# A two-layer gated transformer block: the first loads, the PE work before them, and one tanh are put in another order

## The chip, the cores and the metric

The kernel runs on one core of a Trainium2 chip. The metric is the device time of one execution in microseconds (us); lower is better. The engines are TensorE (PE, with its weight loads as PEld), VectorE (DVE), ScalarE (ACT), GpSimd (POOL) and SyncE (SP), which here only issues DMAs. ACT issues DMAs too, on a queue of its own.

## The reference, cut to what matters

```
x  (8, 256, 512), ctx (8, 256, 512), all fp32
x = x + tanh(g_xattn[0]) * xattn0(layernorm(x), ctx, QW, Qb, KW, Kb, VW, Vb)
x = x + tanh(g_ffn[0])   * moe0(layernorm(x))         # 32 experts, top 8, rerouted
x = x + tanh(g_xattn[1]) * xattn1(layernorm(x), ctx, mask)
x = x + tanh(g_ffn[1])   * moe1(layernorm(x))         # 8 experts, top 2, plus a shared one

xattn0(X1, X2):                                       # the part that the change touches
    q = einsum('ndl,ed->nle', X1, QW) + Qb
    k = einsum('ndl,ed->nle', X2, KW) + Kb
    v = einsum('ndl,ed->nle', X2, VW) + Vb
    H = einsum('nqk,nkd->nqd', softmax(einsum('nqd,nkd->nqk', q, k)), v)
    return swapaxes(H, -1, -2)
```

## The kernel before, in words

Each engine has its own instruction stream, written by hand and held together by semaphores; nothing is reordered by a scheduler. An engine takes its instructions in the order in which they are written, so one that waits holds all behind it. The streams run through four stages: the first cross-attention (eight batches, batch 0 ahead of a loop), the sparse experts of layer 0, the second cross-attention, and the experts of layer 1. x is kept in SBUF as 16 tiles of 128 rows (`X`), two for each batch. It is loaded in four parts of 2, 4, 4 and 6 tiles (`PARTS`), all on SP's queue, with a semaphore `x_in` for each part.

The first attention does not form q and k from the two weights. The product of the query weight and the key weight is formed once and then applied to the normalised x. The function `fuse` on PE does this:
- eight transposes (L899) of the query and key weights in `W[:, 0:2]`, four into bank 4 and four into bank 5; ACT copies each bank to `WN` (L701);
- the product (L904): four matmuls of 256 columns, which the trace shows as eight records, since every fp32 matmul here stands there twice; ACT copies it to `WQK` (L703);
- the weights times the biases `WB` (L910): eight matmuls of one column;
- the product of the two biases (L913): two matmuls of one column; ACT copies bank 7 with all these vectors to `fused` (L705).

Then PE runs batch 0: `project` (L922) applies `WQK` to the normalised tiles `XL`, `shift` (L931) is 8 matmuls of one column, `values` (L939) uses the third weight `W[:, 2]` and the context `C`, and `scores` (L950) is 8 matmuls of 512 columns. `project` of batch 1 follows at once.

On ACT the stream is, in this order: three DMA issues, one square root that brings in its table, the square root over the moments of the first two tiles of x (`roots`, L666, waits for DVE), a tanh over the four gains (L676), the value bias times the first gain (`vbg`, L678), the copies of `fuse`, the evacuations of batch 0, the square root over the other 14 tiles (L666 again), the copies of `values`, and the exponentials. DVE takes the statistics of each part of x as it arrives (L1345, L1350), inverts the roots (L1354), writes the two normalised tiles of the batch (L1358) and then does the softmax. POOL builds the identity `ident` and other constants (counted by `const_ok`) and then adds `vbg` to the tiles of x (L496).

The query, key and value weights come in one transfer of 768 KB behind the first part of x; the semaphore `w_in` counts that, the biases and the gains together (3 x 16).

Of the kernel before, what the change touches and what calls it, by code (L numbers as in the profile page):

```python
# [11 lines left out]
ACT = mybir.ActivationFunctionType  # L12
AX = mybir.AxisListType

P = 128
NB, S, L = 8, 256, 512
T = NB * S // P
TB = S // P
KC = L // P
# [28 lines left out]
def flamingo_kernel(nc, x, ctx, ctx_t, mask, gains, w_qkv, b_qkv, gate0, sim, w_up, w_down,  # L48
# [11 lines left out]
    with es:  # L60
# [3 lines left out]
        def sem(name):  # L64
            return es.enter_context(nc.semaphore(name))
# [25 lines left out]
        ident = sb("ident", [P, P])  # L91
# [141 lines left out]


        x_in = [sem(f"x_in{i}") for i in range(len(PARTS))]
        w_in = sem("w_in")
        routing_in = sem("routing_in")
        ctx_in = sem("ctx_in")
        const_ok = sem("const_ok")
# [78 lines left out]
        def _(sp):  # L318
            def context(n):
                return ctx[bass.ds(n, 1), :, :].rearrange("a (j p) l -> p (a j) l", p=P)  # L320

            for q, (lo, hi) in enumerate(PARTS):
                sp.dma_start(X[:, lo:hi, :], x_v[:, lo:hi, :]).then_inc(x_in[q], 16)
                if q == 0:
                    sp.dma_start(W[:], w_qkv).then_inc(w_in, 16)
            sp.dma_start(gate0_sb[:], gate0).then_inc(routing_in, 16)
            sp.wait_ge(const_ok, 8)
            sp.dma_start(gate1_sb[:, :, 0:E1], gate1).then_inc(routing_in, 16)
# [333 lines left out]
        def _(act):  # L662
            def roots(k, lo, hi, count):

                act.wait_ge(mv_ok[k], count)
                act.activation(rstd[k][:, lo:hi, :], mv[k][:, lo:hi, 1:2], ACT.Sqrt,  # L666
                               bias=eps_t[:, 0:1]).then_inc(std_ok[k], 1)

            act.dma_start(C, ctx[bass.ds(0, 1), :, :].rearrange("a (j p) l -> p (a j) l", p=P)).then_inc(ctx_in, 16)
            act.dma_start(WB[:], b_qkv).then_inc(w_in, 16)  # L670
            act.dma_start(gain_in[:], gains.to_broadcast([P, 4])).then_inc(w_in, 16)
            act.wait_ge(const_ok, 2)
            act.activation(negmax4[:, 0:1], eps_t[:], ACT.Sqrt)
            roots(0, *PARTS[0], PARTS[0][1])
            act.wait_ge(w_in, 48)
            act.activation(gain[:], gain_in[:], ACT.Tanh).then_inc(gain_ok, 1)  # L676
            act.wait_ge(gain_ok, 1)
            act.activation(vbg[:], WB[:, 2, :], ACT.Copy, scale=gain[:, 0:1]).then_inc(vbias_ok, 1)  # L678

            def project(n):  # L680
                for j in range(TB):
                    act.wait_ge(qk_mm, at(n, 3, j + 1))
                    act.activation(qT[:, j, :], bank[j][:], ACT.Identity, bias=fused[:, 2 + j:3 + j]).then_inc(act_attn1, 1)
                act.wait_ge(qk_mm, at(n, 3, 3))
                act.activation(q_shift[:], bank[3][:, 0:QT], ACT.Identity, bias=fused[:, 4:5]).then_inc(act_attn1, 1)
# [17 lines left out]
            act.activation(WQK, bank[6][:].rearrange("p (d e) -> p d e", d=TB), ACT.Copy).then_inc(fused_ok, 1)  # L703
            act.wait_ge(fused_mm, 4)
            act.activation(fused[:], bank[7][:, 0:5], ACT.Copy).then_inc(fused_ok, 1)  # L705
            act.wait_ge(fused_ok, 4)
            project(0)
            roots(0, PARTS[0][1], T, T)
            values(0)
            exps(0)  # L710
# [181 lines left out]
        def _(pe):  # L892
            def fuse():

                for w in range(2):
                    for e in range(TB):
                        for d in range(TB):
                            at_col = e * S + d * P
                            mm = pe.transpose(bank[4 + w][:, at_col:at_col + P], W[:, w, d, e * P:(e + 1) * P], ident[:])  # L899
                    mm.then_inc(fused_mm, 1)  # L900
                pe.wait_ge(fused_ok, 2)
                for d in range(TB):
                    for e in range(TB):
                        mm = pe.matmul(bank[6][:, d * S:(d + 1) * S], WN[:, 0, e, d * P:(d + 1) * P], WN[:, 1, e, :],  # L904
                                       start=(e == 0), stop=(e == TB - 1))
                mm.then_inc(fused_mm, 1)
                for k in range(2):
                    for d in range(TB):
                        for e in range(TB):
                            pe.matmul(bank[7][:, 2 * k + d:2 * k + d + 1], WN[:, k, e, d * P:(d + 1) * P],  # L910
                                      WB[:, 1 - k, e:e + 1], start=(e == 0), stop=(e == TB - 1))
                for e in range(TB):
                    mm = pe.matmul(bank[7][:, 4:5], WB[:, 0, e:e + 1].to_broadcast([P, P]), WB[:, 1, e:e + 1],  # L913
                                   start=(e == 0), stop=(e == TB - 1))
                mm.then_inc(fused_mm, 1)

            def project(n):
# [8 lines left out]
            def shift(n):  # L926

                for j in range(QT):
                    for d in range(TB):
                        tile = XL[:, n * TB + d, j * P:(j + 1) * P]  # L930
                        mm = pe.matmul(bank[3][:, j:j + 1], tile, fused[:, d:d + 1], start=(d == 0), stop=(d == TB - 1))  # L931
                mm.then_inc(qk_mm, 1)
# [37 lines left out]
            for m in range(2):  # L970
                pe.sem_inc(hots_mm[m], 2)
            pe.wait_ge(const_ok, 7)
            pe.wait_ge(w_in, 48)
            fuse()
            pe.wait_ge(fused_ok, 4)
            pe.wait_ge(xl_ready, 2)
            project(0)
            shift(0)
            values(0)
            scores(0, True)  # L980
            for i in range(NB - 1):
# [875 lines left out]
```

## Time and profile before

| | |
|---|---|
| median of 3 runs | 1157.68 us (1152.82 to 1158.64) |
| the profiled execution, its own time | 1156.74 us |
| its span | 1155.0 us |
| busy: PE, DVE, POOL, ACT | 89%, 44%, 39%, 27% |
| mean granted PE clock | 0.93 |
| first matmul starts | 10.37 us |

The span runs from the first instruction to the last; 1.74 us of the profiled execution's own time lie around it. PE is busy for most of the span; it is idle at the very start and between about 250 and 310 us. The granted clock is given as a share of 2.4 GHz: 0.50 is the level of 1.2 GHz. A DMA's issue is a short instruction on SP or ACT, and "to landing" is the time from there until its semaphore has its full count.

### The profile page before, as it was taken

What the parts mean: (1) busy time and instruction counts of PE and PEld (TensorE: products, weight loads), DVE (VectorE), ACT (ScalarE), POOL (GpSimd) and SP (SyncE); (2) the same over time, 40 slices, a digit from 0 to 9 for tenths busy, and PEclk for the clock granted to TensorE, in tenths of its full rate; (3) what the DMA queues carried; (4) which work ended last, traced back from release to release, by engine and by line L of the source; (5) the groups of instructions that cost most, each with busy time, mean ns of one, the idle gap of its engine ahead of it and who ended that gap; (6) DMA issues with size and microseconds to landing.
All of it is one profiled execution on the core that took longest, in us unless ns stands there. A gap on an engine that the chain in (4) does not pass through costs nothing.

```text
span 1155.0 us, 17028 instructions
## 1 busy us (share of the span) xinstructions
PE 1029.3 (89%) x3930; PEld 589.0 (51%) x3931; DVE 503.9 (44%) x1340; ACT 306.3 (27%) x674; POOL 454.0 (39%) x352
## 2 busy tenths in 40 slices
PE   5999999761699999999999999569999999999995
PEld 4655656350345555555555555256544444665663
DVE  4455544769752333333333333356652320444443
ACT  3222222240142222222222222143333212222221
POOL 1100120147303554655654564354170114455653
PEclk9999999975659999999999999879989999999998
DMA  8111111220004677788788778463232023586673
GB/s 285 37 37 55 37 37 54 78 87 0 10 0 120 156 173 199 180 228 209 196 190 197 188 192 216 75 245 107 74 140 81 37 110 142 116 177 145 148 138 48
DMA packets 65473, 142.85 MB, mean 124 GB/s; under 512 B 16279, under 2 KB 16407, under 8 KB 64928
## 3 DMA queue, kind: packets, MB, share of 16 engines
q0 software_dynamic: 25984, 51.56, 23.7%
q1 hardware_dynamic: 38896, 90.36, 23.1%
q10 hardware_dynamic: 560, 0.53, 0.1%
q8 instruction: 16, 0.26, 0.1%
q14 instruction: 17, 0.14, 0.0%
HBM read 105.63 MB, written 47.51 MB: 133 GB/s over the span
## 4 chain that ended last, share of the span: by engine, by line
PE 78%; DMA 7%; DVE 4%; issue 3%; POOL 3%; ACT 2%; DVEq 1%; POOLq 1%; SPq 0%; ACTq 0%
PE bank L1180 19%; PE bank L1140 5%; PE bank L966 5%; PE bank L1301 5%; PE bank L1311 5%; PE bank L950 5%; PE bank L999 4%; PE bank L1131 4%; PE bank L1111 4%; PE bank L1145 3%; PE bank L1254 3%; PE bank L939 3%; PE bank L922 3%; PE bank L1272 2%; PE bank L1151 2%
## 5 line engine op out<-in xcount | busy, mean ns | idle before, releaser
L1180 PE MATMUL bank<-wbuf,XE 128*128 x640 | 220.7, 488 | 3.0 <-DMA wbuf<-w_up 1.8
L1180 PEld LDWEIGHTS bank<-wbuf,XE 128*128 128x128 f32 x640 | 115.2, 190 | 67.4 <-issue 3.7
L577 POOL DMA_INDIRECT x_d<-Y,si x40 | 64.1, 1602 | 83.6 <-DMA x_d<-XL,si 28.0
L1698 DVE TENSOR_TENSOR hm<-bank,sg 128x192 f32<-128x192 f32 x80 | 28.6, 357 | 153.5 <-ACT sg L816 153.5
L577 POOL DMA_INDIRECT x_d<-XL,si x40 | 64.0, 1600 | 66.6 <-DVE Y L1701 30.8
L816 ACT ACTIVATE sg<-bank 128x192 f32<-128x192 f32 x80 | 26.4, 330 | 236.8 <-PE bank L1180 236.6
L1140 PE MATMUL bank<-wbuf,hT 128*128 x160 | 82.1, 595 | 2.1 <-DMA wbuf<-w_down 1.4
L496 POOL TENSOR_TENSOR X<-X,vbg 128x512 f32 x16 | 16.7, 1061 | 148.6 <-DVE XL L1358 141.3
L777 ACT ACTIVATE XE<-bank 128x512 f32<-128x512 f32 x116 | 68.7, 592 | 20.9 <-PE bank L999 12.6
L1180 PE MATMUL bank<-cbuf,XE 128*128 x288 | 69.0, 382 | 2.8 <-ACT XE L777 2.8
L1131 PE MATMUL bank<-cbuf,hT 128*128 x144 | 68.1, 595 | 1.6 <-issue 1.6
L558 POOL DMA_INDIRECT XG<-rows_d,gi x54 | 56.8, 1052 | 24.2 <-issue 14.4
L558 POOL DMA_INDIRECT XL<-rows_d,gi x54 | 57.4, 1063 | 22.3 <-issue 15.0
L966 PE MATMUL bank<-big,qkv 128*128 128x512 f32 x128 | 58.6, 612 | 3.0 <-DVE big L1399 3.0
L1301 PE MATMUL bank<-XL,wbuf 128*128 128x512 f32 x128 | 58.0, 613 | 0.0
L1311 PE MATMUL bank<-wbuf,big 128*128 128x512 f32 x128 | 57.4, 609 | 0.3 <-DVE lg L1468 0.3
L1180 PEld LDWEIGHTS bank<-cbuf,XE 128*128 128x128 f32 x288 | 51.9, 190 | 10.3 <-issue 4.7
L950 PE MATMUL bank<-qkv 128*128 128x512 f32 x128 | 56.2, 592 | 0.0
L644 POOL TENSOR_TENSOR Y<-Y,X 128x512 f32<-128x512 f32 x16 | 21.2, 1330 | 86.2 <-ACT Y L874 86.2
L1624 DVE COPY hT<-bank 128x256 f32<-128x256 f32 x80 | 33.9, 423 | 45.7 <-PE bank L1151 44.4
L1345 DVE BATCH_NORM_STATS2 stats<-X 128x6 f32<-128x512 f32 (+1 forms) x64 | 40.1, 680 | 21.9 <-DMA X<-x_d 11.2
L1111 PE MATMUL bank<-hot_g,hot_p 128*128 128x162 f16 (+1 forms) x160 | 40.8, 431 | 9.3 <-DVE hot_p L1603 9.3
(268 smaller groups left out, 1730.8 us busy)
## 6 DMA issues: line engine op xcount, KB each, us to landing
wbuf<-w_up SPq DMA_DIRECT2D x32, 768.0 KB, 6.4
cbuf<-w SPq DMA_DIRECT2D x16, 512.0 KB, 4.8
wbuf<-w_down SPq DMA_DIRECT2D x32, 192.0 KB
wbuf<-w_down SPq DMA_DIRECT2D x32, 128.0 KB
x_d<-X SPq DMA_DIRECT2D x8, 512.0 KB, 2.8
rows_d<-XL SPq DMA_DIRECT2D x4, 1024.0 KB, 6.5
cbuf<-ctx_t SPq DMA_DIRECT2D x8, 512.0 KB, 4.0
cbuf<-ctx SPq DMA_DIRECT2D x8, 512.0 KB, 3.6
```

Of the source, the lines that this page charges most:

```text
L558: pool.indirect_dma_start(out=XG[b][:, 0:width], out_offset=None, in_=rows, in_offset=bass.IndirectOffsetOnAxis(ap=index, axis=0), bounds_ ...
L577: pool.indirect_dma_start(out=dest, out_offset=bass.IndirectOffsetOnAxis(ap=si[b][:, 0:1], axis=0), in_=Y[b][:], in_offset=None, bounds_ch ...
L777: act.activation(XE[:], bank[0][:].rearrange("p (c q) -> p c q", c=KC), ACT.Copy).then_inc(M["xe_ready"], 1)
L950: mm = pe.matmul(bank[4 + j][:], qT[:, e, j * P:(j + 1) * P], C[:, e, :], start=(e == 0), stop=(e == TB - 1))
L966: mm = pe.matmul(bank[d][:], v[:, k, d * P:(d + 1) * P], attnT[:, k, :], start=(k == 0), stop=(k == QT - 1))
L999: mm = pe.transpose(dst[:, c * P:(c + 1) * P], src[:, c * P:(c + 1) * P], ident[:])
L1111: mm = pe.matmul(bank[LIST_BANKS[m]][:, 0:G + 2], hot_p[b][:, :, k], hot_g[b][:, 0:G + 2, k], start=False, stop=False)
L1131: mm = pe.matmul(bank[3 + b][:], hT[0:size, k, :], wd(k), start=(k == 0), stop=(k == 1))
L1140: pe.matmul(bank[3 + b][:], hT[:, 2 * (b % 2), :], wd, start=True, stop=False)
L1180: mm = pe.matmul(bank[1][:, 0:width], XE[:, c, :], place(wu, e, c), start=(c == 0), stop=(c == KC - 1))
L1301: mm = pe.matmul(bank[(2, 5)[f % 2]][:], sw1_sb[:, c, f * P:(f + 1) * P], XT5[:, c, 4 * q * P:(4 * q + 4) * P], start=(c == 0), stop=(c == ...
L1311: mm = pe.matmul(bank[3 + t % 2][:], hT4[q % 2][:, f, t % 4 * P:(t % 4 + 1) * P], sw2_sb[:, f, :], start=(f == 0), stop=(f == KC - 1))
```

## The change

There are five edits.

1. The query and key weights (512 KB) are SP's first transfer, ahead of all of x. The value weight (256 KB) goes out last on ACT's queue.
2. On ACT's queue the biases and the gains go ahead of the context. `w_in` now counts the first two weights and the biases; a new semaphore `v_in` counts the gains and the value weight.
3. PE runs three matmuls of 512 columns on the identity into bank 0 as soon as `ident` is there. Nobody reads their result; `project` overwrites it.
4. In `fuse`, the product of the two biases is written ahead of the wait for the copies of the transposed weights, and not at the end.
5. On ACT the tanh goes behind the copy of `fused`, and `vbg` behind the evacuations of batch 0's `project`.

```diff
+            sp.dma_start(W[:, 0:2], w_qkv[:, 0:2]).then_inc(w_in, 16)
             for q, (lo, hi) in enumerate(PARTS):
                 sp.dma_start(X[:, lo:hi, :], x_v[:, lo:hi, :]).then_inc(x_in[q], 16)
-                if q == 0:
-                    sp.dma_start(W[:], w_qkv).then_inc(w_in, 16)
...
+            act.dma_start(WB[:], b_qkv).then_inc(w_in, 16)
+            act.dma_start(gain_in[:], gains.to_broadcast([P, 4])).then_inc(v_in, 16)
             act.dma_start(C, ctx[bass.ds(0, 1), :, :].rearrange("a (j p) l -> p (a j) l", p=P)).then_inc(ctx_in, 16)
-            act.dma_start(WB[:], b_qkv).then_inc(w_in, 16)
-            act.dma_start(gain_in[:], gains.to_broadcast([P, 4])).then_inc(w_in, 16)
+            act.dma_start(W[:, 2:3], w_qkv[:, 2:3]).then_inc(v_in, 16)
             act.wait_ge(const_ok, 2)
             act.activation(negmax4[:, 0:1], eps_t[:], ACT.Sqrt)
             roots(0, *PARTS[0], PARTS[0][1])
-            act.wait_ge(w_in, 48)
-            act.activation(gain[:], gain_in[:], ACT.Tanh).then_inc(gain_ok, 1)
-            act.wait_ge(gain_ok, 1)
-            act.activation(vbg[:], WB[:, 2, :], ACT.Copy, scale=gain[:, 0:1]).then_inc(vbias_ok, 1)
...
             act.activation(fused[:], bank[7][:, 0:5], ACT.Copy).then_inc(fused_ok, 1)
+            act.wait_ge(v_in, 32)
+            act.activation(gain[:], gain_in[:], ACT.Tanh).then_inc(gain_ok, 1)
             act.wait_ge(fused_ok, 4)
             project(0)
+            act.wait_ge(gain_ok, 1)
+            act.activation(vbg[:], WB[:, 2, :], ACT.Copy, scale=gain[:, 0:1]).then_inc(vbias_ok, 1)
             roots(0, PARTS[0][1], T, T)
...
                     mm.then_inc(fused_mm, 1)
+                for e in range(TB):
+                    pe.matmul(bank[7][:, 4:5], WB[:, 0, e:e + 1].to_broadcast([P, P]), WB[:, 1, e:e + 1],
+                              start=(e == 0), stop=(e == TB - 1))
                 pe.wait_ge(fused_ok, 2)
...
-                for e in range(TB):
-                    mm = pe.matmul(bank[7][:, 4:5], WB[:, 0, e:e + 1].to_broadcast([P, P]), WB[:, 1, e:e + 1],
-                                   start=(e == 0), stop=(e == TB - 1))
                 mm.then_inc(fused_mm, 1)
...
             pe.wait_ge(const_ok, 7)
-            pe.wait_ge(w_in, 48)
+            for k in range(3):
+                pe.matmul(bank[0][:], ident[:], ident[:].unsqueeze(1).to_broadcast([P, KC, P]), start=True, stop=True)
+            pe.wait_ge(w_in, 32)
             fuse()
             pe.wait_ge(fused_ok, 4)
             pe.wait_ge(xl_ready, 2)
             project(0)
             shift(0)
+            pe.wait_ge(v_in, 32)
             values(0)
```

The streams show it as follows. First PE, from its second instruction to batch 0's `shift`, before (`big` holds `WN`, `qkv` holds `WQK`, `bank` is PSUM):

```order
L891 UNCONDITIONAL_BRANCH [waits barrier_Pool_Activation_PE_DVE_SP_release]
L899 MATMUL bank<-ident,W 128x128 [waits w_in,const_ok]
L899 MATMUL bank<-ident,W 128x128 x7
L904 MATMUL bank<-big 128x256 [waits fused_ok]
L904 MATMUL bank<-big 128x256 x3
L910 MATMUL bank<-WB,big 128x1 x8
L913 MATMUL bank<-WB 128x1 x2
L922 MATMUL bank<-XL,qkv 128x512 [waits xl_ready,fused_ok]
L922 MATMUL bank<-XL,qkv 128x512 x3
L931 MATMUL bank<-fused,XL 128x1 x8
```

And the same place now:

```order
L891 UNCONDITIONAL_BRANCH [waits barrier_Pool_Activation_PE_DVE_SP_release]
L974 MATMUL bank<-ident 128x512 [waits const_ok]
L974 MATMUL bank<-ident 128x512 x2
L899 MATMUL bank<-ident,W 128x128 [waits w_in]
L899 MATMUL bank<-ident,W 128x128 x7
L902 MATMUL bank<-WB 128x1 x2
L907 MATMUL bank<-big 128x256 [waits fused_ok]
L907 MATMUL bank<-big 128x256 x3
L913 MATMUL bank<-WB,big 128x1 x8
L922 MATMUL bank<-XL,qkv 128x512 [waits xl_ready,fused_ok]
```

The three new matmuls stand in front, and the two of the bias product have moved from behind L910 (now L913) to the gap between the transposes and the product.

ACT, from its DMA issues to batch 0's `project`, before (`W` and `WB` are weights and biases, `rstd` is the root over x's moments):

```order
L669 DMA qkv<-ctx 128x2x512
L670 DMA WB<-b_qkv 128x6
L671 DMA gain_in<-gains 128x4
L673 ACT_TABLE_LOAD
L673 ACTIVATE negmax<-eps_t 128x1 [waits const_ok]
L666 ACTIVATE rstd<-mv,eps_t 128x2 [waits mv_ok0]
L676 ACT_TABLE_LOAD
L676 ACTIVATE gain<-gain_in 128x4 [waits w_in]
L678 ACTIVATE vbg<-WB,gain 128x2 [waits gain_ok]
L701 ACTIVATE big<-bank 128x512 [waits fused_mm] x2
L703 ACTIVATE qkv<-bank 128x512 [waits fused_mm]
L705 ACTIVATE fused<-bank 128x5 [waits fused_mm]
```

And now:

```order
L668 DMA WB<-b_qkv 128x6
L669 DMA gain_in<-gains 128x4
L670 DMA qkv<-ctx 128x2x512
L671 DMA W<-w_qkv 128x512
L673 ACT_TABLE_LOAD
L673 ACTIVATE negmax<-eps_t 128x1 [waits const_ok]
L665 ACTIVATE rstd<-mv,eps_t 128x2 [waits mv_ok0]
L697 ACTIVATE big<-bank 128x512 [waits fused_mm] x2
L699 ACTIVATE qkv<-bank 128x512 [waits fused_mm]
L701 ACTIVATE fused<-bank 128x5 [waits fused_mm]
L703 ACT_TABLE_LOAD
L703 ACTIVATE gain<-gain_in 128x4 [waits v_in]
```

The root over x's moments still stands ahead of the copies of the transposed weights; tanh and its table load stand behind the copy of `fused`.

## Rows read from the trace of the kernel before

**Rows 1.** The page: span, busy time, and the chain by engine.

```profile
span 1155.0 us, 17028 instructions
PE 1029.3 (89%) x3930; PEld 589.0 (51%) x3931; DVE 503.9 (44%) x1340; ACT 306.3 (27%) x674; POOL 454.0 (39%) x352
PE 78%; DMA 7%; DVE 4%; issue 3%; POOL 3%; ACT 2%; DVEq 1%; POOLq 1%; SPq 0%; ACTq 0%
```

**Rows 2.** Chain of waits, 0 to 60 us: start, duration, engine and line.

```profile
1.88 8.35 DMA gain_in<-gains
...
10.37 1.96 PE bank L899 x8
...
12.35 0.60 ACT big L701
...
12.99 3.78 PE bank L904 x8
16.77 1.97 PE bank L910 x16
18.74 0.46 PE bank L913 x4
...
19.45 5.40 PE bank L922 x8
...
26.98 5.38 PE bank L939 x16
32.35 6.87 PE bank L950 x16
39.22 3.43 PE bank L922 x8
...
53.06 3.45 PE bank L939 x16
```

**Rows 3.** DMA issues, 0 to 10 us: count, size, median us to landing.

```profile
X<-x SPq DMA_DIRECT2D x2, 1024.0 KB, 11.4
...
W<-w_qkv SPq DMA_DIRECT2D x1, 768.0 KB, 6.6
qkv<-ctx ACTq DMA_DIRECT2D x1, 512.0 KB, 5.0
X<-x SPq DMA_DIRECT2D x1, 512.0 KB, 4.6
```

**Rows 4.** Stretches: their bounds, length, busy PE, PEld, DVE, ACT, POOL, PEclk, DMA, GB/s.

```profile
8.00:10.00 2.00, 0.00 (x0) 0.00 (x0) 0.57 (x2) 0.64 (x1) 0.00 (x0) 1.00 0.71 202
10.00:11.00 1.00, 0.63 (x3) 0.67 (x4) 0.00 (x0) 0.50 (x2) 0.00 (x0) 1.00 1.04 406
17.30:20.60 3.30, 3.03 (x20) 2.47 (x21) 1.67 (x4) 0.28 (x2) 0.00 (x0) 1.00 1.11 337
20.70:24.00 3.30, 3.30 (x5) 1.35 (x4) 2.93 (x18) 0.69 (x1) 0.00 (x0) 0.50 1.08 272
```

**Rows 5.** Timeline, 0 to 46 us: start, duration, [idle before, releaser].

```profile
1.99 0.28 POOL L481 TENSOR_SCALAR_AFFINE_SELECT below<-below 128x128 bf16<-128x128 bf16 x1
...
5.44 1.28 DVE L1345 BATCH_NORM_STATS2 stats<-X 128x6 f32<-128x512 f32 x2 [5.32 <-DMA X<-x]
...
7.04 0.29 ACT L666 ACTIVATE rstd<-mv,eps_t 128x2 f32<-128x2 f32 x1 [3.18 <-DVE mv L1350]
7.36 1.28 ACT L676 ACT_TABLE_LOAD   x1
...
12.13 2.47 DVE L1345 BATCH_NORM_STATS2 stats<-X 128x6 f32<-128x512 f32 x4 [3.56 <-DMA X<-x]
...
22.63 1.04 DVE L1350 BATCH_NORM_AGGREGATE mv<-stats 128x2 f32<-128x6 f32 x14
...
28.76 1.00 DVE L1358 TENSOR_SCALAR XL<-X,mv,rstd 128x512 f32<-128x512 f32 x2
...
34.11 0.69 DVE L1387 TENSOR_REDUCE neg<-bank 128x1 f32<-128x512 f32 x1 [4.35 <-PE bank L950]
```

More of the change, by code:

```diff
@@ L235, in flamingo_kernel @@
         x_in = [sem(f"x_in{i}") for i in range(len(PARTS))]
-        w_in = sem("w_in")
+        w_in, v_in = sem("w_in"), sem("v_in")
         routing_in = sem("routing_in")
@@ L909, in fuse @@
                         for e in range(TB):
-                            pe.matmul(bank[7][:, 2 * k + d:2 * k + d + 1], WN[:, k, e, d * P:(d + 1) * P],
-                                      WB[:, 1 - k, e:e + 1], start=(e == 0), stop=(e == TB - 1))
-                for e in range(TB):
-                    mm = pe.matmul(bank[7][:, 4:5], WB[:, 0, e:e + 1].to_broadcast([P, P]), WB[:, 1, e:e + 1],
-                                   start=(e == 0), stop=(e == TB - 1))
+                            mm = pe.matmul(bank[7][:, 2 * k + d:2 * k + d + 1], WN[:, k, e, d * P:(d + 1) * P],
+                                           WB[:, 1 - k, e:e + 1], start=(e == 0), stop=(e == TB - 1))
                 mm.then_inc(fused_mm, 1)
```

## The prediction, made before the changed kernel ran

> **What bounds the kernel now.** I read the page first: PE is busy for 1029.3 of 1155.0 us, and 78% of the chain that ended last is PE [rows 1]. So what is worth something is an earlier start of PE's stream, a stall in it, or a higher clock. Then the chain of waits over the first 60 us, since all five edits lie there [rows 2]. Its first long piece is the transfer of the gains, issued at 1.88 us and landed 8.35 us later, at 10.2. PE starts its first transpose at 10.37, the product at 12.99, batch 0's `project` at 19.45, and batch 1's at 39.22, and from there on the chain is PE without a gap. What moves batch 1's `project` moves the end, unless something late in absolute time holds it.
>
> Third, the DMA issues [rows 3]. The reader is to see that neither the weights (1.32 + 6.6 = 7.9 us) nor the first part of x (0.83 + 4.6 = 5.4) is the last to land: the tiny gains are, because they stand behind a context of 512 KB on ACT's queue. Last, the clock. The page's record says 1.00 up to 20 us, but durations say otherwise. The eight records of L904 (256 columns) take 3.78 us, 0.43 apart, and L939 of the same width takes 3.45 us for sixteen at 53 us, 0.215 apart [rows 2]: L904 ran at 1.2 GHz though no row says so. From 20.7 to 24.0 the record does say 0.50; before that, PE had only the one-column matmuls of L910 and L913 and a short wait behind it [rows 4]. L922 took 5.40 us there against 3.43 later, and L939 5.38 against 3.45 [rows 2].
>
> **The change part by part.** *Start of PE.* The three new matmuls can start when `ident` is there; POOL has it and the constants counted with it done by 2.3 us [rows 5], so I take 2.4. They are six records of 512 columns. At the half clock that is 2 x 0.43 = 0.85 each, from L904 [rows 2], 5.1 us in all, to 7.5; if the clock rises on the way, to 6.3 at the earliest. The query and key weights land by then: the first transfer of SP's queue took 4.6 us for the same 512 KB [rows 3]. So the transposes start at about 7.0 instead of 10.37 and take 1 to 2 us.
>
> *What is late next.* PE's product waits for two copies on ACT, and ACT's stream has the root over x's first two tiles ahead of them. Before, the tiles landed at 5.4, DVE had the moments at 7.0 and ACT the root at 7.33 [rows 5]: 1.9 us from landing. That cost nothing while PE waited for the gains. Now x is second on SP's queue. Earliest landing: 5.4 plus another 512 KB at 406 GB/s, 1.3 us [rows 4], so 6.7. Latest: 7.9, where the weights landed in second place with 256 KB more in front [rows 3]. I take 7.6, near the late end, because the gains now travel at the same time, and while they did so before, at 8 to 10 us, the core moved 202 GB/s against 406 right after [rows 4]. Root done: 7.6 + 1.9 = 9.5. Two copies of 0.60 with their gaps: 1.3. The product starts at 10.8 instead of 12.99: **-2.2 us** (-3.1 to -1.9).
>
> The Trainium skill's page "DMA: Bandwidth & Descriptors", section "Queues, rings and completion order", says that each DMA engine takes turns between the queues it has work for, a packet at a time. Few bytes on ACT's queue can then cost SP's queue many turns. By that rule alone the landing would be at the late end.
>
> *The product.* L904's eight records take 3.42 us at the half clock and 1.72 at the full one: between 0 and -1.7. Whether the clock is high depends on the new matmuls and on the idle 2 us between transposes and product. I take **-0.85**, the middle, with both ends kept.
>
> *The bias product* leaves the path, where it took 0.46 [rows 2]: **-0.45**. It now lies in the wait for the copies; without that cover it would cost the same 0.46 again.
>
> *Tanh.* On ACT its table load (1.28) [rows 5] and itself (0.2) now come behind `fused`. The first evacuation of `project` is due 1.7 us after that, half of L922's 3.43 [rows 2], later at the half clock. So it is just hidden: 0, at worst +0.2. It waits for the value weight too, fourth on ACT's queue. That is due around 11 us against a need at 15; the worst I can see is the landing of the last part of x, over by 19 us, when SP's and ACT's early transfers are all through. `vbg` delays POOL's additions by 8 us, and these are read when batch 0's result is added, not before batch 1's `project` is through at 42.6 [rows 2]: 0.
>
> *Batch 0 behind it.* L922 and L939 each lost some 1.95 us to the low clock [rows 2]. The one-column matmuls that precede each drop are still there, so I expect the same kind of drop; but before had two out of two, and a shifted stream may miss one. From -3.9 to +3.4 (both wholly at half clock: 6.9 us each, +1.5 and +1.5, with some for L950). I take **-0.5**.
>
> *Does it carry?* The other 14 tiles have their moments at 23.67, as before [rows 5], as the bytes ahead of them are the same. ACT's root can then end at 24.0, and batch 1's tiles are normalised at 25.6 instead of 29.8 [rows 5], and DVE starts batch 0's maxima there at the earliest. Before, they started at 34.11 [rows 5], 1.8 us after L950's start; shifted by 4 us that is 30.1, so there are over 4 us to spare. Only a shift of over 8.5 us would meet this wait.
>
> **Sum:** -2.2 - 0.85 - 0.45 - 0.5 = -4.0 us. Against the profiled execution's own 1156.74 us: 1152.7. That execution is 0.9 us under the median shown, 1157.68, so against the median it is -5.0 us, or -0.43%. A measurement of this kernel hardly tells less than 0.5% (5.8 us) from no change: its own three runs lie 5.8 us apart.
>
> **The rivals.** *A, the whole prologue at the full clock.* x lands at 6.7, the clock rises during the new matmuls and stays: -3.1 - 1.7 - 0.45 on the way to `project`, and at least one of L922 and L939 misses its drop, -1.95 to -3.9. That is -7.2 to -9.1; I take -8.5: 1148.2. For it: the clock rose at some point before 17.3 after only 3.8 us of L904. Against it: 2 us of idle before the product, and low clocks after one-column work in two places out of two. Chance 0.22.
>
> *B, the three matmuls buy nothing.* The clock falls again before the product, since PE has only transposes and a wait there, and L904 runs at 1.2 GHz as before. Then -2.2 - 0.45 = -2.65: 1154.1. For it: rows 4, where a busy but thin stretch was followed by 0.50. Chance 0.2. The Trainium skill's page "TensorE: Matmul & The Clock Gate", Part 4, "PE-mode transpose", says that transposes do not engage the full clock; by it B would be the rule. No row here isolates transposes, so I leave it at that chance.
>
> *C, slower: x's first tiles land late behind the weights.* ACT's root holds the copies, and each us of lateness is one us of PE. Product = landing + 3.2, so the start turns into a loss once the tiles land after 12.99 + 0.45 - 3.2 = 10.2. If they land where the third transfer of SP's queue did, at 12.1, where L1345 starts on it [rows 5], the product starts at 15.3: +2.3 - 0.45, with `project` wholly at the half clock +1.5: +3.4, that is 1160.1. Against it: the second transfer was there at 7.9 with more bytes. Chance 0.06.
>
> *D, it doesn't do what it says*: the start comes earlier, but the late DVE and ACT work of batch 0 gives it all back: 1156.7. Against it: the 4 us to spare. Chance 0.04.
>
> **How the numbers follow.** The forecast, 1152.7, has 0.48 (its own range 1150 to 1155), A 0.22, B 0.2, C 0.06, D 0.04. The range of 8 in 10 takes in A and B and most of D: 1148 to 1157.5. Faster by over 0.5% means under 1151.9: nearly all of A, a quarter of the forecast, a little of B, in all 0.36. Slower by over 0.5% would be above 1163.5; C does not reach it alone, only with the scatter of the runs: 0.05. Within 0.5%: 0.59.
>
> **What would show it.** Right: six records of L974 from 2.4 us; transposes near 7; ACT's root over the first tiles ends near 9.5 and releases the copies, so PE's wait before the product is put down to ACT, not to a weight DMA; product at about 10.8, `project` at 14.5 to 16.4, batch 1's `project` 3 to 6 us ahead of 39.22, and that distance kept to the end. Wrong: `project` before 13.5 or after 17; ACT waiting for `v_in`; an evacuation of `project` held by tanh; batch 1's `project` waiting for `XL`; a lead that shrinks in later batches.

## The result: the gain is there and of the size forecast, the time lies below the range

| | before | changed |
|---|---|---|
| first measurement, median (4 runs each) | 1155.34 us | 1147.45 us (1138.13 to 1148.39) |
| ratio | | 0.9934 (95% interval 0.9904 to 0.9963) |
| the profiled execution | 1156.74 us | 1147.57 us |
| all measurements, mean | 1153.4 us (128 runs) | 1148.9 us (39 runs) |
| difference of the means | | -4.5 us, plus or minus 1.3 |

The forecast was 1152.7 us, 4.0 under its starting point, with a range of 1148 to 1157.5. The first measurement lies 0.55 us below the range. It took three more measurements of the same kernel (ratios 0.9980, 0.9958 and 0.9949) to see that the change is worth 0.2% to 0.7% by the sample, 0.39% in the mean. In the last row and in every difference of means below, the number behind "plus or minus" (in tables "+-") is twice the standard error. Two runs in a slow state are left out of the means, 1578 us of the changed kernel and 1161.8 us of the kernel with the lead taken away. The sample matters here: the means of the changed kernel's four measurements lie 10.2, 2.0, 4.6 and 5.3 us under those of before taken with them, and without the first of them the difference is 4.0.

The chain of waits of the changed kernel, 0 to 44 us (start, duration, engine and line), answers to [rows 2]:

```profile
1.26 6.84 DMA X<-x
...
8.12 1.30 DVE stats L1348 x2
...
9.45 0.26 DVE mv L1353 x2
...
9.73 0.29 ACT rstd L665
10.02 0.98 ACT big L697 x2
...
11.05 3.06 PE bank L907 x8
14.11 3.22 PE bank L913 x16
...
17.58 5.91 PE bank L922 x8
23.49 1.69 PE bank L931 x16
...
25.62 3.69 PE bank L939 x16
29.31 6.87 PE bank L950 x16
36.17 3.43 PE bank L922 x8
```

L907 is the product, L913 the weights times the biases, L697 the copies of the transposed weights; L922, L931, L939, L950 are as before. The reader is to see three things. The long first piece is no longer the transfer of the gains but that of x's first tiles, and between it and the product (L907) stand DVE's statistics, ACT's root and ACT's two copies: the wait was replaced, not removed. The product starts at 11.05 instead of 12.99, batch 1's `project` at 36.17 instead of 39.22 (the chain lets it begin when `scores` ends; its first matmul starts 0.16 us earlier, and that is the time given everywhere below). And L913, the weights times the biases, takes 3.22 us; it took 1.97 as L910 of before.

The clock answers for the last, in stretches of the changed kernel (bounds, length, busy PE, PEld, DVE, ACT, POOL, PEclk, DMA share, GB/s), as in [rows 4]:

```profile
5.00:8.00 3.00, 3.00 (x6) 1.28 (x5) 0.00 (x0) 0.00 (x0) 0.00 (x0) 1.00 0.70 209
9.00:11.50 2.50, 0.83 (x7) 0.72 (x6) 1.83 (x6) 1.27 (x3) 0.00 (x0) 1.00 1.05 402
12.00:17.00 5.00, 5.00 (x21) 4.56 (x20) 3.94 (x7) 0.60 (x1) 0.00 (x0) 0.50 1.05 387
17.50:22.00 4.50, 4.42 (x5) 1.85 (x6) 2.88 (x5) 2.05 (x4) 0.00 (x0) 0.50 1.09 344
```

PE stood still from 9.4 to 11.05, and from 12 to 22 us it had 1.2 GHz, through over half of the product, all of L913 and most of `project`.

### The profile page after: what moved, and what is told of

The parts are those of the page before. It is cut to its first block, busy times and chain, and to the rows that moved or that the text cites. A ratio compares the mean times of both kernels' runs of the same rounds, so it can differ in the third digit from the quotient of the medians.

```text
span 1145.9 us, 17040 instructions
## 1 busy us (share of the span) xinstructions
PE 1030.0 (90%) x3936; PEld 589.2 (51%) x3937; DVE 504.0 (44%) x1340; ACT 306.2 (27%) x674; POOL 453.3 (40%) x352
## 4 chain that ended last, share of the span: by engine, by line
PE 79%; DMA 6%; DVE 4%; issue 3%; POOL 3%; ACT 2%; DVEq 1%; POOLq 1%; SPq 0%; ACTq 0%
PE bank L1183 20%; PE bank L1143 5%; PE bank L966 5%; PE bank L1314 5%; PE bank L1304 5%; PE bank L950 5%; PE bank L1002 4%; PE bank L1134 4%; PE bank L1114 4%; PE bank L1148 3%; PE bank L1257 3%; PE bank L922 3%; PE bank L939 2%; PE bank L1275 2%; PE bank L1154 2%
## 5 line engine op out<-in xcount | busy, mean ns | idle before, releaser
L777 ACT ACTIVATE XE<-bank 128x512 f32<-128x512 f32 x116 | 68.8, 593 | 19.5 <-PE bank L1002 11.2
L1183 PEld LDWEIGHTS bank<-cbuf,XE 128*128 128x128 f32 x288 | 51.9, 190 | 10.3 <-issue 4.7
L950 PE MATMUL bank<-qkv 128*128 128x512 f32 x128 | 56.2, 592 | 0.0
```

What stands on the lines that cost most here:

```text
L777: act.activation(XE[:], bank[0][:].rearrange("p (c q) -> p c q", c=KC), ACT.Copy).then_inc(M["xe_ready"], 1)
L950: mm = pe.matmul(bank[4 + j][:], qT[:, e, j * P:(j + 1) * P], C[:, e, :], start=(e == 0), stop=(e == TB - 1))
L1183: mm = pe.matmul(bank[1][:, 0:width], XE[:, c, :], place(wu, e, c), start=(c == 0), stop=(c == KC - 1))
```

## The experiments

Sixteen measurements of ten kernels ran in four groups, each group on one chip. Start of the transposes, product, batch 0's `project` and batch 1's `project` are from each one's profile; means are over all runs of a kernel, against the 1153.4 us of before's 128 (the means of before in the four groups lie between 1153.1 and 1153.6).

| kernel | transposes | product | project 0 | project 1 | mean us (runs) | less before |
|---|---|---|---|---|---|---|
| before, two profiles | 10.4, 10.5 | 13.0, 13.1 | 19.5, 19.1 | 39.1, 38.7 | 1153.4 (128) | |
| changed, four profiles | 7.6, 6.6, 6.8, 6.6 | 11.1, 11.1, 11.2, 11.0 | 17.6, 17.0, 15.1, 17.1 | 36.0, 37.7, 34.7, 37.7 | 1148.9 (39) | -4.5 +- 1.3 |
| without the three matmuls, two | 4.9, 5.1 | 11.1, 11.2 | 17.0, 18.5 | 33.2, 39.1 | 1151.3 (23) | -2.2 +- 1.5 |
| copies first | 6.9 | 8.7 | 12.7 | 30.6 | 1146.5 (12) | -7.0 +- 1.7 |
| gains last | 7.6 | 10.3 | 14.2 | 33.8 | 1145.6 (7) | -7.8 +- 3.5 |
| both, three | 7.6, 7.5, 6.9 | 9.4, 9.2, 8.7 | 13.4, 13.2, 12.6 | 33.0, 32.8, 30.5 | 1145.1 (21) | -8.3 +- 1.3 |
| both, no three matmuls, two | 5.1, 4.9 | 7.7, 7.5 | 13.9, 13.4 | 30.1, 29.6 | 1146.7 (18) | -6.7 +- 1.9 |
| transfers only | 5.3 | 15.5 | 23.6 | 42.1 | 1155.7 (12) | +2.3 +- 1.6 |
| small transfers first, alone | 8.8 | 11.5 | 17.3 | 35.2 | 1151.5 (12) | -1.9 +- 1.6 |
| lead taken away | 7.1 | 11.1 | 18.6 | 34.7 | 1153.6 (11) | +0.2 +- 2.8 |

**Group 1: is the gain behind the prologue real?** In the first pair of profiles the lead grew from 3.05 us at batch 1's `project` to 9.2 at the end. First the kernel before and the changed kernel, unchanged.

> The kernel before, once more, against itself. It gives a second profile of before and the scatter of repeated runs. Theory H (the gain beyond the prologue is real and comes from the shift of the PE stream): 1153 to 1158 us, ratio 1.00, and the stages behind the first attention as long as in the first profile of before to within 1 us each. Theory S (the stages behind it scatter by some us from run to run, and the one profile of the changed kernel met short ones): the same time and ratio, but the stretch from the first routing to the end differs by 2 us or more between the two profiles of before.

Measured: ratio 1.0011 (0.9992 to 1.0031), and 1152.09 us for the profiled execution, 4.65 less than the first one of the same kernel. The experts of layer 0 (first to last matmul of L1180) took 377.8 us in the first profile and 374.5 in the second. PE's waits there, first profile of before and second (engine and line, what it waited for, us in total, times, longest):

```profile
PE bank L1180 <- DMA wbuf<-w_up: 1.8, 1, 1.8
PE bank L1140 <- DMA wbuf<-w_down: 1.4, 1, 1.4
PE bank L1180 <- ACT XE L777: 1.0, 1, 1.0
```

```profile
PE bank L1180 <- ACT XE L777: 1.0, 1, 1.0
PE bank L1151 <- DVE hm L1698: 0.4, 1, 0.4
```

The same kernel waited 3.2 us for two late weight transfers once, and not at all the other time. That is theory S: the two executions of one kernel differ by 4.65 us, as much as the change brings in the mean, and nearly all of it lies behind the prologue.

> The changed kernel, once more. Theory H: ratio 0.993 again, batch 1's project near 36.2 us, and the later stages again about 6 us shorter in sum than before's. Theory S: the prologue's lead of about 3 us is repeated, the later 6 us are not; ratio 0.995 to 0.998.

Measured: 1151.48 us median, ratio 0.9980 (0.9958 to 1.0001), batch 1's `project` at 37.74. By the ratio S again; but S also expected the lead of about 3 us once more, and it was 0.9 to 1.3 against the two profiles of before.

The lead taken away, by four more unread matmuls:

```diff
             pe.wait_ge(xl_ready, 2)
+            for k in range(4):
+                pe.matmul(bank[0][:], ident[:], ident[:].unsqueeze(1).to_broadcast([P, KC, P]), start=True, stop=True)
             project(0)
```

> The changed kernel with four more unread matmuls of 512 columns ahead of batch 0's project (eight records, 3.4 us at the full clock, 6.8 us at the half clock), which take the prologue's lead away: batch 1's project starts at about 38 to 40 us, as before. Theory H: with the lead gone the later gain is gone too, ratio 0.998 to 1.002. Theory L (the later gain comes from something else in the change, such as the code's place or the table and load order, not from the lead): batch 1's project at 39, but the later stages still 6 us shorter, ratio 0.995. Theory S: ratio 1.000 with a scatter like before's.

Measured: ratio 1.0006 (0.9977 to 1.0034), single runs from 1143.6 to 1158.5. The mean fits a lost lead, but the profile does not: its batch 1's `project` starts at 34.69, not at 38 to 40. From L907 (1.99 us for eight) to L939 (3.69 for sixteen) this execution ran at the full clock, so the four matmuls (3.70 us) were made up for by the low clock that was missed. The profiled execution (1148.12 us) is also the second fastest of the twelve. Inconclusive by itself.

The changed kernel without the three unread matmuls:

```diff
-            for k in range(3):
-                pe.matmul(bank[0][:], ident[:], ident[:].unsqueeze(1).to_broadcast([P, KC, P]), start=True, stop=True)
             pe.wait_ge(w_in, 32)
```

> The changed kernel without the three unread matmuls. PE then starts its transposes when the weights land (about 5.1 us) at the half clock and ends them at 7. The copies wait for ACT's root at 10.0 all the same, so the product starts at 11.0 as in the changed kernel. If the three matmuls matter only by the clock, L907 runs wholly at the half clock (3.4 us against 3.06): project at 17.6 to 18.0 and the time within 1 us of the changed kernel's. If they held the transposes back in a way that mattered, project would start earlier than 17.6.

Measured: ratio 0.9982 (0.9959 to 1.0006). The product starts at 11.07 though the transposes start at 4.90: the copies wait for ACT's root, whatever PE does first. But batch 1's `project` is at 33.19, earlier than in any profile of the changed kernel. Its chain, 0 to 44 us:

```profile
11.07 3.78 PE bank L907 x8
14.85 1.87 PE bank L913 x16
...
16.96 3.70 PE bank L922 x8
20.66 1.69 PE bank L931 x16
...
22.79 3.69 PE bank L939 x16
26.48 6.87 PE bank L950 x16
33.35 3.43 PE bank L922 x8
```

By the durations the product ran at 1.2 GHz, and nearly everything behind it at 2.4. By this profile the three matmuls cost 3 us. But it is the fastest of its twelve runs (1146.63 us); their mean is 0.6 us above that of the changed kernel in this group, within 1 us as expected. Group 4 comes back to this.

**Group 2: what holds the product?** ACT's copies ahead of its root:

```diff
-            roots(0, *PARTS[0], PARTS[0][1])
...
             for w in range(2):
                 act.wait_ge(fused_mm, w + 1)
                 act.activation(WN[:, w], bank[4 + w][:].rearrange("p (e d) -> p e d", e=TB), ACT.Copy).then_inc(fused_ok, 1)
+            roots(0, *PARTS[0], PARTS[0][1])
```

> The changed kernel with ACT's two copies of the transposed weights ahead of its root over x's first tiles. Theory R (the root holds the copies, and with them the product): the product starts about 0.2 us after the second copy, at 9.2 to 9.6 instead of 11.05, and project at 14.5 to 16; ratio 0.995 to 0.997. Rival W (the product is held by PE's own work or the weights): product at 11 as before. Theory C (the stall of 2 us behind the transposes is what lets the clock fall in the product): the low clock around 12 to 22 us is gone or shorter, and project(0) to values(0) takes 5.7 to 6.5 us instead of 8.

Measured: ratio 0.9939 (0.9915 to 0.9964); product at 8.71, even under the forecast, `project` at 12.65. From its timeline:

```profile
8.11 1.29 DVE L1348 BATCH_NORM_STATS2 stats<-X 128x6 f32<-128x512 f32 x2 [7.99 <-DMA X<-x]
...
8.71 1.99 PE L907 MATMUL bank<-big 128*128 128x256 f32 x8 [0.40 <-ACT big L696]
```

Theory R holds: the wait that took the place of the gains' was the order on ACT. x's landing is where it was (DVE starts on the tiles at 8.11, in the changed kernel at 8.12), and the product no longer waits for it. Theory C (the stall behind the transposes lets the clock fall) is not shown. The product (1.99 us) and L913 (1.69) did run at the full clock here, with 0.40 us of idle before the product; but so they did in two profiles with a stall of 2.6 and 3.0 us, the one with the lead taken away and the third of the changed kernel. `project` had the low clock from 13.1 on and took 5.40, and `project` to `values` took 7.5 us, not the 5.7 to 6.5 expected.

The transfer of the gains behind the context and the value weight:

```diff
             act.dma_start(WB[:], b_qkv).then_inc(w_in, 16)
-            act.dma_start(gain_in[:], gains.to_broadcast([P, 4])).then_inc(v_in, 16)
             act.dma_start(C, ctx[bass.ds(0, 1), :, :].rearrange("a (j p) l -> p (a j) l", p=P)).then_inc(ctx_in, 16)
             act.dma_start(W[:, 2:3], w_qkv[:, 2:3]).then_inc(v_in, 16)
+            act.dma_start(gain_in[:], gains.to_broadcast([P, 4])).then_inc(v_in, 16)
```

> The changed kernel with the transfer of the gains last on ACT's queue, behind context and value weight. If its small packets hold up the transfer of x's first tiles beside it, these land at 6.2 to 7.0 us instead of 8.1, and as the root and the copies hang on them, the product starts at 9.2 to 10 instead of 11.05. If the landing is set by bytes alone (context and x share the engines), it stays within 0.4 us of 8.1. The gains then land late, at 12 to 14 us, and tanh (due at about 16) is not held.

Measured: ratio 0.9908 (0.9873 to 0.9944). DVE's first statistics and one stretch of this kernel:

```profile
7.35 1.29 DVE L1348 BATCH_NORM_STATS2 stats<-X 128x6 f32<-128x512 f32 x2 [7.23 <-DMA X<-x]
```

```profile
5.00:8.00 3.00, 3.00 (x6) 1.29 (x5) 0.65 (x2) 0.00 (x0) 0.00 (x0) 1.00 1.01 356
```

With the 2 KB of gains out of the way the core moves 356 GB/s from 5 to 8 us, where the changed kernel moved 209, and x's tiles land 0.8 us earlier, at 7.3. Neither expectation hit (6.2 to 7.0, or within 0.4 of 8.1). A likely reason, not isolated, is that the context now comes in beside x (7.2 us from issue to landing instead of 9.6). The product starts at 10.27, 0.8 us earlier: it hangs on the landing one to one. The Trainium skill's page "DMA: Bandwidth & Descriptors", section "Queues, rings and completion order", has each DMA engine take turns between queues. The trace agrees: 2 KB on ACT's queue hold up 512 KB on SP's by 0.8 us. The seven runs gain 3.4 us on the changed kernel, plus or minus 3.7; that says nothing beyond the 0.8, and the profiled execution (1154.25 us) is the slowest of the seven.

> Both edits together: copies first, gains last. The copies no longer wait for x, so the earlier landing is worth nothing more at the product, which starts at 9.2 to 9.6 as with the copies alone. Time as copies_first within 1 us.

Measured: ratio 0.9914 (0.9887 to 0.9942), product at 9.44. The two don't add up at the product, as expected: nothing there waits for x any more. It starts 0.7 us later than with the copies alone because the three unread matmuls took 5.49 us here and 4.77 there. The mean of the nine runs lies 2.3 us under that of the copies alone, where 1 was expected; that is within the scatter.

> Both edits, and without the three unread matmuls. The transposes start when the weights land, at about 4.9 us, at the half clock, end at 6.9, and nothing holds the product but the copies: it starts at 7.6 to 7.9 and, if wholly at the half clock, project at 13.3 to 13.8, 4 us ahead of the changed kernel and 5.5 ahead of before. If the three matmuls pay, both beats this one; if they only hold the transposes back to 7, this one is the fastest of all: ratio 0.992 to 0.995, batch 1's project at 30 to 32 us. It then comes near batch 1's tiles (normalised at 26 us) without waiting for them.

Measured: ratio 0.9954 (0.9926 to 0.9982), product at 7.74, `project` at 13.86, batch 1's at 30.08. Nearly all steps as expected, the earliest batch 1 so far, and no better time.

**Group 3: which part brings the gain?**

> The changed kernel a third time. Its first measurement gave a ratio of 0.9934, its second 0.998. If the second is the true size (a lead of 1.3 to 3 us at batch 1's project and nothing behind it), this one lies at 0.9965 to 0.999; if the first is, at 0.993 to 0.995. Batch 1's project at 36 to 38 us, the product at 11.0 to 11.1, whatever the rest does.

Measured: 1149.66 us, ratio 0.9958 (0.9935 to 0.9980), between the two bands; product at 11.19, batch 1's `project` at 34.73, earlier than the 36 to 38 expected. Its chain:

```profile
11.19 1.99 PE bank L907 x8
13.18 1.69 PE bank L913 x16
...
15.12 5.40 PE bank L922 x8
...
22.65 5.38 PE bank L939 x16
```

The same kernel, the same start of the product, and another pattern of clocks: product and L913 at 2.4 GHz, and both L922 and L939 with a stretch at 1.2, just as before's.

The kernel before with the changed transfers alone (the order on ACT's queue and the waits on `w_in` and `v_in`, PE's too, as in the change; tanh ahead of the copies, as before):

```diff
+            sp.dma_start(W[:, 0:2], w_qkv[:, 0:2]).then_inc(w_in, 16)
...
-                if q == 0:
-                    sp.dma_start(W[:], w_qkv).then_inc(w_in, 16)
...
             roots(0, *PARTS[0], PARTS[0][1])
-            act.wait_ge(w_in, 48)
+            act.wait_ge(w_in, 32)
+            act.wait_ge(v_in, 32)
             act.activation(gain[:], gain_in[:], ACT.Tanh).then_inc(gain_ok, 1)
```

> The kernel before with the changed order of transfers alone; tanh and vbg stay ahead of the copies on ACT, and PE has no unread matmuls. Transposes at 5 us, but ACT's tanh waits for the value weight (landed at about 11.3 in the changed kernel), and the copies stand behind it: product at about 13.1, no earlier than before's 12.99, and ratio 0.999 to 1.002. Rival: the root, not tanh, holds the copies here too; then the product starts at 11.1 and the ratio is as the changed kernel's.

Measured: ratio 1.0019 (1.0000 to 1.0037), so no gain, and by the means 2.3 us slower, plus or minus 1.6. Its chain, 0 to 44 us:

```profile
2.26 10.32 DMA W<-w_qkv
...
12.65 1.28 ACT L677
...
14.48 0.98 ACT big L702 x2
...
15.51 3.78 PE bank L905 x8
```

PE's transposes start at 5.27, half the time of before, and the product comes 2.5 us later than before's. ACT stands on the value weight until 12.6, then loads tanh's table (this load comes after the wait here; in the kernel before it came ahead of it, at 7.36 [rows 5]), and the product starts at 15.5, 2.4 us later than forecast. So the move of tanh is no tidying: without it the new transfers are no gain.

The kernel before with one line moved, biases and gains ahead of the context:

```diff
-            act.dma_start(C, ctx[bass.ds(0, 1), :, :].rearrange("a (j p) l -> p (a j) l", p=P)).then_inc(ctx_in, 16)
             act.dma_start(WB[:], b_qkv).then_inc(w_in, 16)
             act.dma_start(gain_in[:], gains.to_broadcast([P, 4])).then_inc(w_in, 16)
+            act.dma_start(C, ctx[bass.ds(0, 1), :, :].rearrange("a (j p) l -> p (a j) l", p=P)).then_inc(ctx_in, 16)
```

> The kernel before with one edit: on ACT's queue the biases and gains go ahead of the context; the weights stay one transfer behind x's first tiles. PE then waits for the weights: transposes at 8.0 to 9.0 instead of 10.37, product 2.6 us later at 10.6 to 11.6. If this simple edit gives the changed kernel's whole gain, the product starts by 11.1 and the ratio is that of the changed kernel or better; if the new order of the weights is what matters, it starts at 12 or later.

Measured: ratio 0.9987 (0.9969 to 1.0004), product at 11.46 against 11.05 to 11.19 in the changed kernel. One moved line gives four fifths of the change's earlier product; in the mean it gives -1.9 us (plus or minus 1.6) of -4.5.

> The changed kernel with copies first and gains last, once more. If its ratio of 0.9914 was the true size, it comes again at 0.990 to 0.9935; if it was partly the scatter of the later stages, at 0.994 to 0.996, which is what a lead of 5 to 7 us at batch 1's project gives (32.98 us before in this kernel against 38.7 to 39.1 in the kernel before).

Measured: 1147.33 us, ratio 0.9946 (0.9926 to 0.9967), in the second band: the 0.9914 was partly scatter.

**Group 4: the size, and the three matmuls,** all on one chip.

> The changed kernel a fourth time. Over the first three measurements (28 runs) its mean lies 4.1 us under before's (106 runs), with single measurements at 0.9934, 0.998 and 0.9958. If 4.1 us is the true size, the ratio is again 0.995 to 0.998. The product at 11.0 to 11.2 us; batch 1's project anywhere from 33 to 38, by where the low clock falls.

Measured: ratio 0.9949 (0.9929 to 0.9969), product at 11.03, batch 1's `project` at 37.68. That is just under the band expected; a gain of this size is there again.

> The changed kernel without the three unread matmuls, again. Its one profile had a larger lead than the changed kernel's (33.2 against 36.0 us at batch 1's project), yet its 12 runs had a mean 2.3 us above the changed kernel's 28. If the three matmuls pay, its ratio is again 0.001 to 0.003 above the changed kernel's of this call; if they don't, the two are equal or this one is lower.

Measured: ratio 0.9976 (0.9958 to 0.9995), 0.0027 above the changed kernel's. Its second profile, of the slowest of its eleven runs (1156.46 us), is the other case. Chain, 0 to 44 us:

```profile
11.24 3.78 PE bank L907 x8
15.03 3.22 PE bank L913 x16
...
18.50 6.38 PE bank L922 x8
24.88 1.69 PE bank L931 x16
...
27.00 5.38 PE bank L939 x16
```

The product is the same as in its first profile to 0.2 us, and yet batch 1's `project` comes at 39.1 instead of 33.2: by their durations L913, L922 and L939 each had the low clock this time, for all or part of their length. One kernel, one place, 5.9 us apart.

> Copies first and gains last, a third time: ratio 0.991 to 0.9955, product at 9.2 to 9.5 us, 3 to 5 us under the changed kernel of this call.

Measured: 1143.45 us, ratio 0.9926 (0.9902 to 0.9949). Product at 8.65, earlier than the 9.2 forecast, since its three matmuls ended sooner. Its chain, 0 to 44 us, shows what bounds this kernel's start:

```profile
1.74 0.28 POOL ident L478
2.02 0.26 POOL below L480
...
2.32 4.71 PE bank L974 x6
7.04 0.45 PE bank L899 x4
...
7.51 1.09 ACT big L696 x2
...
8.65 2.00 PE bank L907 x8
10.64 1.69 PE bank L913 x16
```

There is no transfer left in it. The three unread matmuls themselves are now the longest piece ahead of the product.

> Copies first, gains last, no unread matmuls, again. If the three pay here too, it lies 1 to 3 us above both_third though its product starts 1.5 us earlier (7.7 us); if they don't, it lies 1 to 3 us under it, since the earlier start is then all there is.

Measured: 1145.52 us, ratio 0.9927 (0.9900 to 0.9953). Over all runs the version without the three matmuls lies 1.6 us above, plus or minus 2.2; for the changed kernel the same comparison gives 2.3, plus or minus 1.8. But the 2.3 holds two measurements of the changed kernel that have no counterpart, the first one among them, which was the lowest. Within the groups that ran both, the differences are 0.6 and 2.9 (plus or minus 2.6 each), 1.8 together, plus or minus 1.9. So whether the three matmuls pay stays open in both kernels.

The best version is the changed kernel with copies first and gains last: 1145.1 us, 8.3 under before (plus or minus 1.3) and 3.9 under the changed kernel (plus or minus 1.7). In the two groups that ran both it lies 1.7 and 3.7 under it. That it is better than the copies first alone is not shown (1.4, plus or minus 2.0).

## Why the prediction was wrong where it was, and right where it was

**Start of PE.** Right. Forecast 7.0, measured 7.6, 6.6, 6.8 and 6.6.

**What is late next.** Right in mechanism and place. x's first tiles at 8.1 (forecast 7.6, at the latest 7.9), root done at 10.0 (9.5), product at 11.0 to 11.2 (10.8), so -2.0 instead of -2.2. That the order on ACT was to blame was shown by moving it: product at 8.7 to 9.4.

**The product.** Forecast -0.85, in the middle of 0 to -1.7. In the four profiles it took 3.06, 2.47, 1.99 and 2.58 us against 3.78 in the profile of before that the forecast used (3.60 in the second): -0.7 to -1.8, -1.3 in the mean. The middle was near, on the cautious side.

**The bias product.** -0.45 as such was right. What I missed stands right behind it: the sixteen one-column records. I costed them at nothing because they were not touched. They took 1.97 us before (1.68 in its second profile), and 3.22 where the clock was low, 1.69 where it was high. This term, +1.25 in three profiles and -0.3 in the third of the four, has no place in the sum.

**Tanh.** Right. Its table load stands from 17.54 to 18.82 and it ends at 19.04; the first evacuation of `project`, at 21.46, waits for PE. Nothing waited for `v_in`.

**Batch 0.** Forecast -0.5 between `project` and batch 1's `project`. Before took 19.6 us twice; the changed kernel 18.4, 20.7, 19.6 and 20.6. On average +0.2: the drop I hoped to miss was missed once, in `values`, and the one in `project` was longer in three of four profiles. The forecast tied each drop to the one-column matmuls ahead of it. But in before PE ran `project` at the full clock from 19.45 to 20.6 between the two (granted clock 1.00), and in two profiles (the lead taken away, and the first without the three matmuls) the one-column records were followed by no drop at all. What sets the place of the drops stays open.

**Carrying.** Right in effect, with less to spare than forecast. From the changed kernel's timeline:

```profile
26.97 0.31 ACT L665 ACTIVATE rstd<-mv,eps_t 128x14 f32<-128x14 f32 x1
...
31.06 0.69 DVE L1390 TENSOR_REDUCE neg<-bank 128x1 f32<-128x512 f32 x1 [2.20 <-PE bank L950]
```

DVE's maxima still waited for PE, but after 2.2 us of idle (3.6 to 3.9 in the other three profiles), not the over 4 to spare. The forecast had ACT's root end at 24.0, when the moments are there; in ACT's stream it stands behind batch 0's evacuations, which end at 25.5, and needs its table again. Even the version that has batch 1's `project` at 29.6 does not wait for its tiles.

**Sum.** At batch 1's `project` the four profiles give -2.3 us in the mean, against -4.0 forecast: the one-column records and batch 0 took back what the product gained. The time gives -4.5, plus or minus 1.3. So that the size came out near the forecast is in part luck. The trace can say how much the 2 us between the two mean. The profiled execution's time less the start of batch 1's `project` is what lies behind that place. Over all 18 profiles it is 1111.0 to 1120.4 us, with a standard deviation of 2.4, and it has no relation to that start (correlation 0.1): a lead is carried one to one, on top of this scatter. Four profiles against two can differ by 4 us from it alone. The scatter shows in the stages, 374.5 and 377.8 us for the experts of layer 0 before. That the change moves anything behind batch 1's `project` is not shown.

**The step that failed** is the last: the sum was taken from the profiled execution's own 1156.74 us, and the range was drawn for the mechanisms only. That execution was 3.3 us above before's mean of 1153.4; I set it against a median of three runs, 1157.68, which was 4.3 above it. From 1153.4 the same sum gives 1149.4, and the changed kernel's mean is 1148.9. The first measurement lies 5.3 us under the forecast. Of these, 3.3 are the starting point, 0.5 is the gain (4.5 instead of 4.0), and 1.5 is luck of the draw: a median of four runs, one of them at 1138.13, 1.5 under the mean of 39. The scatter of single runs has a standard deviation of 2.7 us for before and 3.8 for the changed kernel (1138 to 1157), so a median of four lies some 2 us either way, and the range, from a centre 3.3 us too high, left no room for that at its lower end. The prediction even named the 5.8 us between three runs, and used them to say what counts as faster or slower, not for the range. Within the sum, the term that had no price is the one-column records (0, measured +1.25 in three profiles of four).

**The rivals.** A (all at the full clock) did not occur in four profiles. Its clock did occur with the lead taken away, where everything from L907 to L939 ran at the full clock, and copies first comes near it with a drop in `project` alone. B has two parts. That the product would run at 1.2 GHz as before is refuted: it took 1.99 to 3.06 us in the changed kernel's four profiles, and 3.78 in all four profiles without the three matmuls. The transposes gained as well, 1.04 to 1.43 us against 1.94. That the three buy no time is not refuted: 1.8 us, plus or minus 1.9, between runs taken together; and without them batch 1's `project` starts no later by the profiles (36.1 against 36.5 us in the mean). The Trainium skill's page "TensorE: Matmul & The Clock Gate", Part 4, "PE-mode transpose", by which transposes do not engage the full clock, would have made B the rule. PE had other matmuls ahead of the transposes in every profile of the changed kernel, and where it had none the product behind the transposes took 3.78 us four times, which agrees with that rule; but no run here tests it by itself. C did not occur. D was half of the story of the first repeat, and only by scatter: nothing of batch 0 on DVE or ACT held PE.

## What to carry to other kernels

When a transfer is moved to the front, follow what stood in front of it to the engine that needs it, and ask what is written behind that wait: here a square root that nobody was in a hurry for held two copies that everybody was, and moving it brought the gain from 4.5 to 7.0 us (the 2.5 between them plus or minus 2.0), and to 8.3 together with the gains sent last. Take the starting point of a forecast from many runs, not from the one execution that was profiled, and give the range the scatter of a median of few runs on top of the mechanisms. And when a stretch has matmuls of one column in it, price it at both clocks, the untouched instructions too.

## What the runs showed of the hardware that I had not expected

- The granted clock makes one kernel's prologue come out 5.9 us apart with the same start of its product (batch 1's `project` at 33.2 and 39.1 us).
- A broadcast of 2 KB slowed a 512 KB transfer on another queue. From 5 to 8 us the core moved 198 to 209 GB/s in the changed kernel's four profiles, and 356 with the gains sent last (339 and 343 in two profiles with the copies first as well).
- The record of the granted clock can read 1.00 where the durations are those of 1.2 GHz. In the second profile without the three matmuls, L913 has this row and still took 3.22 us, as it did at a recorded 0.50 in the changed kernel; the spacing of matmuls tells the clock where the record does not.

```profile
15.00:18.00 3.00, 3.00 (x17) 3.00 (x15) 2.77 (x5) 0.60 (x1) 0.00 (x0) 1.00 1.06 380
```

- Sixteen one-column records take 1.69 us at 2.4 GHz and 3.22 at 1.2 GHz, though they stream a single column each. Each has a weight load of its own, and these are busy for 1.97 us (copies first) and 3.75 us (changed kernel) beside them.
